# Routing of a mixture of experts moved into the slots of a preceding attention

**Profiler page.** How to read it: one execution, slowest core, us unless ns; L and a number is a source line. 1 busy time by engine, 2 the same in 40 slices (tenths; PEclk the granted TensorE clock), 3 DMA queues, 4 the chain that set the end, 5 groups by cost and what they waited for, 6 DMA issues and landing times. The chain is left out here.

```text
span 2162.9 us, 29477 instructions
## 1 busy us (share of the span) xinstructions
PE 2063.7 (95%) x10526; PEld 1746.3 (81%) x10526; DVE 1461.7 (68%) x2118; ACT 1097.6 (51%) x1993; POOL 814.1 (38%) x562
## 2 busy tenths in 40 slices
PE   7999999999999999999999999999999996748998
PEld 6888888888888888888888888888888885736776
DVE  5777677777767777877767777676667775682332
ACT  4555555565655555655555556555555553522333
POOL 1333333453333333533333335333333331153554
PEclk9999999999999999999999999999999999558999
DMA  4656555446555544466655554454444443733554
GB/s 134 148 123 146 127 123 126 117 117 165 126 144 122 121 118 119 104 159 146 146 123 127 127 122 117 110 146 111 111 112 111 111 98 91 263 99 79 98 98 77
DMA packets 248592, 268.31 MB, mean 124 GB/s; under 512 B 101560, under 2 KB 183480, under 8 KB 248448
## 3 DMA queue, kind: packets, MB, share of 16 engines
q1 hardware_dynamic: 238416, 243.45, 46.0%
q0 software_dynamic: 9888, 22.98, 5.1%
q10 hardware_dynamic: 144, 0.00, 0.0%
HBM read 114.21 MB, written 21.82 MB: 63 GB/s over the span
## 5 line engine op out<-in xcount | busy, mean ns | idle before, releaser
L410 POOL TENSOR_TENSOR pT_lo<-moved,pT_hi 128x512 fp32r<-128x512 f32 x252 | 327.7, 1312 | 647.6 <-ACT pT_hi L445 608.5
L481 ACT ACTIVATE probs<-ps_scores,neg_max 128x1024 f32<-128x1024 f32 x252 | 281.4, 1117 | 136.2 <-DVE neg_max L569 115.1
L569 DVE TENSOR_REDUCE neg_max<-ps_scores 128x1 f32<-128x1024 f32 x256 | 313.5, 1225 | 35.8 <-PE ps_scores L23 24.6
L576 DVE STREAM_TRANSPOSE blocks<-probs 128x1024 f32<-128x1024 f32 x252 | 311.3, 1235 | 0.0
L21 PE MATMUL ps_proj<-wvp_hi,ctxT_hi 128*128 128x256 f32 x1024 | 290.3, 283 | 8.3 <-DVE kT_second_lo L544 7.3
L445 ACT ACTIVATE pT_hi<-moved 128x512 fp32r<-128x512 f32 x504 | 277.0, 624 | 38.6 <-DMA moved<-blocks 35.3
L23 PE MATMUL ps_proj<-wvp_hi,ctxT_lo 128*128 128x256 f32 x1024 | 289.9, 283 | 0.0
L22 PE MATMUL ps_proj<-wvp_lo,ctxT_hi 128*128 128x256 f32 x1024 | 289.9, 283 | 0.0
L544 DVE TENSOR_TENSOR v_lo<-ps_proj,v_hi 128x256 fp32r<-128x256 f32 x256 | 106.1, 415 | 175.3 <-ACT v_hi L445 174.4
L21 PEld LDWEIGHTS ps_proj<-wvp_hi,ctxT_hi 128*128 128x128 f32 x1024 | 195.7, 191 | 18.9 <-DVE kT_second_lo L544 7.0
L21 PE MATMUL ps_oT<-pT_hi,v_hi 128*128 128x512 f32 x512 | 202.0, 394 | 2.7 <-DVE pT_lo L544 2.5
(11 more groups left out here) (220 smaller groups left out, 4396.4 us busy)
## 6 DMA issues: line engine op xcount, KB each, us to landing
moved<-blocks SPq DMA_DIRECT2D x1008, 128.0 KB, 2.4
wqk_raw<-in_L_xattn_Wk_dram SPq DMA_DIRECT2D x64, 256.0 KB, 3.4
wqk_raw<-in_L_xattn_Wq_dram SPq DMA_DIRECT2D x64, 256.0 KB, 3.1
wv_raw<-in_L_xattn_Wv_dram SPq DMA_DIRECT2D x32, 512.0 KB, 5.0
wo_raw<-in_L_xattn_Wo_dram SPq DMA_DIRECT2D x64, 256.0 KB, 2.6
w_raw<-_ffn_expert_gate_up_dram SPq DMA_DIRECT2D x32, 256.0 KB, 3.2
stage<-in_ctx_dram SPq DMA_DIRECT2D x96, 64.0 KB, 2.5
stage<-in_x_dram SPq DMA_DIRECT2D x4, 1024.0 KB, 6.0
```

What stands on the lines that cost most here:

```text
L410: nc.gpsimd.tensor_tensor(out, whole, high.bitcast(F32), ALU.subtract).then_inc(ready, 1)
L481: nc.scalar.activation(probs[:, i % 2] if n < N - 1 else last_probs[:, i], ps_scores[i % 2][:], ACT.Exp, bias=neg_max[:, ring, i:i + 1], a ...
L569: nc.vector.tensor_reduce(neg_max[:, ring, i:i + 1], ps_scores[i % 2][:], AX_X, ALU.max, negate=True).then_inc(max_ready, 1)
L576: nc.vector.transpose(blocks[:, :, i].rearrange("p c k j -> p k c j"), probs[:, i % 2].rearrange("p (k c j) -> p k c j", c=NB, j=BLK)).the ...
```

**Starting point.**

| what | value |
| --- | --- |
| time, median of 3 runs | 2165.11 us (2162.17 to 2165.26) |
| profiled execution, its own time | 2164.66 us |
| its span in the profile | 2162.9 us |
| TensorE (PE) busy | 2063.7 us, 95% |
| VectorE (DVE) busy | 1461.7 us, 68% |
| ScalarE (ACT) busy | 1097.6 us, 51% |
| GpSimd (POOL) busy | 814.1 us, 38% |
| DMA, mean | 124 GB/s |

**Reference program.**

```python
# x: (4, 512, 512), ctx: (4, 1024, 512); H, HD = 16, 128; 8 experts, top 2, inner width 256
def xattn(inputs_q, inputs_kv, Wq, Wk, Wv, Wo):
    q = (inputs_q @ Wq).reshape(b, sq, H, HD) * (1.0 / np.sqrt(HD))
    k = (inputs_kv @ Wk).reshape(b, skv, H, HD)
    v = (inputs_kv @ Wv).reshape(b, skv, H, HD)
    attn = softmax(einsum('bqhd,bkhd->bhqk', q, k))
    return einsum('bhqk,bkhd->bqhd', attn, v).reshape(b, sq, H * HD) @ Wo

def ffn(hs, router_gate, expert_gate_up, expert_down):
    probs = softmax(hs @ router_gate.T)
    scores, idx = top_k(probs, 2)
    scores = scores / sum(scores)
    for each token and each of its two experts e:
        inter = hs[token] @ expert_gate_up[e]
        h = inter[1::2] * silu(inter[0::2])
        out[token] += (h @ expert_down[e]) * score

x = x + tanh(g_xattn) * xattn(layernorm(x), ctx, Wq, Wk, Wv, Wo)
x = x + tanh(g_ffn) * ffn(layernorm(x), router_gate, expert_gate_up, expert_down)
```

**Change tried.** Attention, routing and experts become one program with one allocation. The rows of batches 0 to 2 are loaded again, normalized, scored, chosen, ranked and marked in slots 7 to 11 of the next batch, as further steps of the same lists. A pair's place is counted in virtual tiles, `expert * 2T + rank`, so that no size of an expert has to be known; the marks of a batch are added into `token_of`, and one product with `tile_of` at the end picks the 39 real tiles out of 128 virtual ones. The last batch is routed from `acc` when attention ends. Expert weights (24 units of two k-blocks) are laid over attention's buffers as those come free: loading starts in the last slot, and five low parts are made in the last two slots. The new work on the PE of the three early batches is in `turn_rows`, `logits_of`, `ranks` and `add_mark`. The expert tiles keep their steps. The code that forms the PREPARATION of a next batch is moved among slots 5 to 14. The core of the diff:

```diff
-def attention(nc, x, ctx_in, g_xattn, wq, wk, wv, wo, x2):
+def flamingo_block(nc, x, ctx_in, g_xattn, g_ffn, wq, wk, wv, wo, router, gate_up, down, out):
+    x2 = out
+    sums = out.rearrange("b s d -> (b s) d")
...
+            probs = over("probs", [P, 2, SK])
+            oT = over_halves("oT", [P, SQ])
+            woh = over_halves("woh", [P, D])
...
+            stage = over("stage", [P, 3, QT, D])
...
+        with ExitStack() as shared:
+            last_hT = over("last_hT", [P, QT, D])
+            last_h = over("last_h", [P, QT, D])
+            last_counts = over("last_counts", [P, D])
+
+        with ExitStack() as shared:
+            below_raw = over("below_raw", [P, SHARED])
+            w_raw = []
...
+        weights = sb("weights", [P, E, 2, KW, D], F32R)
...
+            5: [(("k", 0), [("flip", 0)])],
+            6: [(("k", 0), [("flip", 1)])],
+            12: [(("k", 0), [("flip", 2)])],
+            13: [(("k", 0), [("flip", 3)])],
+            14: [(("k", 0), [("flip", 4)]), (("t", 0), [("high", 0), ("high", 1), ("high", 2), ("low", 0), ("low", 1)]),
+                 (("q", 0), [("flip", 5), ("high", 3), ("low", 2)]), (("v", 2), [("high", 8), ("low", 3), ("low", 8)]),
                  (("v", 3), [("high", 9), ("low", 9)])],
...
+        ROUTING = {
+            7: [(("k", 0), [("h_stats", (0, 1))]), (("q", 0), [("h_stats", (2, 3))]), (("v", 2), [("h_aggr", 0)])],
+            8: [(("q", 0), [("h_std", 0)]), (("v", 2), [("h_rstd", 0), ("h_rows", (0, 1))])],
+            9: [(("k", 0), [("h_rows", (2, 3))]), (("t", 0), [("h_store", 0)]),
+                (("v", 0), [("h_turn", 0)]), (("pv", 0), [("logits", 0)]),
+                (("pv", 1), [("h_turn", 1)]), (("pv", 2), [("logits", 1)]),
+                (("pv", 3), [("h_turn", 2)]), (("q", 0), [("logits", 2)]),
+                (("pv", 4), [("h_turn", 3)]), (("pv", 6), [("logits", 3)])],
+            10: [(("norm", 0), [("counts", 0)]), (("k", 0), [("convert", 0), ("pick_first", 0)]),
+                 (("q", 0), [("pick_second", 0)]), (("wqk", 0), [("second_exp", 0)]), (("v", 2), [("gains", 0)]),
+                 (("pv", 6), [("ranks", 0)]), (("v", 3), [("ranks_read", 0)])],
+            11: [(("k", 0), [("place", 0)]),
+                 (("q", 0), [("mark", 0), ("mark", 1), ("mark", 2)]), (("pv", 4), [("add_mark", 0), ("add_mark", 1), ("add_mark", 2)]),
+                 (("v", 2), [("mark", 3), ("mark", 4), ("mark", 5)]), (("pv", 6), [("add_mark", 3), ("add_mark", 4), ("add_mark", 5)]),
+                 (("ot", 0), [("mark", 6), ("mark", 7)]), (("v", 3), [("add_mark", 6), ("add_mark", 7), ("fold", 0)])]}
+
+        WEIGHT_STEPS = {
+            N - 1: [(("pv", 4), [("w_high", 0), ("w_low", 0)]), (("ot", 0), [("w_high", 1), ("w_low", 1)])],
+            N: [(("pv", 0), [("w_high", 2), ("w_low", 2)]), (("pv", 3), [("w_high", 3), ("w_low", 3)]),
+                (("pv", 5), [("w_high", 4), ("w_low", 4)]), (("pv", 7), [("w_high", 5)])]}
+        LAST_W_LOW = 4
+
         def kinds(steps, *of):
             return [step for step in steps if step[0] in of]
...
+            for table, wanted in ((PREPARATION, next_batch(n)), (ROUTING, routed_batch(n))):
+                if wanted is not None:
+                    for before, added in table.get(n % H, []):
+                        place = steps.index(before)
+                        steps[place:place] = added
+            if n == 0:
+                steps.insert(steps.index(("v", 0)), ("router", 0))
+            if n in WEIGHT_STEPS:
+                for before, added in WEIGHT_STEPS[n]:
                     place = steps.index(before)
                     steps[place:place] = added
             return [(kind, i) for kind, i in steps if exists.get(kind, True)]
 
+        def unit_slices(u):
...
+            def load_rows(n):
+
+                c = routed_batch(n)
+                if next_batch(n) is not None:
+                    sp.wait_ge(xn_stored, 16 * next_batch(n))
+                else:
+                    sp.wait_ge(conv_low_dve, len(LOW_ON_DVE) * (B - 1))
+                    sp.wait_ge(conv_low_pool, len(LOW_ON_POOL) * (B - 1))
+                sp.wait_ge(acc_moved, 16 * (2 * c + 2))
+                sp.dma_start(xn, x2_v[c]).then_inc(hx_loaded, 16)
...
                 load_weights(n + 1)
+                if n == N - 1:
+
+                    sp.wait_ge(proj_done, units_before(N - 1))
+                    load_experts(0, 2)
                 load_wo(n)
-                if n >= H and n % H == LOOKBACK - 1:
+                if n == N - 1:
+                    load_experts(2, 3)
...
+            sp.wait_ge(scores_done, QT * N)
+            sp.wait_ge(blocks_moved, MOVED * (N - 1))
+            for parity in range(2):
+                sp.wait_ge(pT_low[parity], ST // 2 * (N - 1))
+            load_experts(3, 5)
+
+            sp.wait_ge(turned, ST)
+            sp.wait_ge(pv_done, ST * N)
+            load_experts(5, 8)
+            store_gains(B - 1)
+            tiles["sync"](sp)
...
+            make_counts(B - 1)
+            for u in range(LAST_W_LOW + 1, WEIGHT_UNITS):
+                if u not in UNITS_OF_DVE:
+                    w_low(u)
+            pool.wait_ge(h_stored, 16 * (B - 1))
+            pool.wait_ge(last_h_stored, 16)
+            pool.wait_ge(gains_stored, 16 * B)
+            tiles["gpsimd"](pool, slots_ready, experts_listed)
...
+            nc.scalar.activation(spare, eps, ACT.Sqrt).then_inc(table_swapped, 1)
+            for u in range(6, 9):
+                w_high(u)
+            h_std(B - 1)
+            act.wait_ge(out_bank_free, 1 + QT * N)
+            nc.scalar.dma_start(x2_v[B - 1], acc[:]).then_inc(acc_moved, 16)
+            act.wait_ge(counts_ready, B)
+            for t in range(QT):
+                act.wait_ge(hT_done, QT * (B - 1) + t + 1)
+                high(last_hT[:, t], turn_banks[t], hT_ready)
+            act.wait_ge(h_ready, QT * B)
+            nc.scalar.dma_start(h_v[B - 1], last_h[:]).then_inc(last_h_stored, 16)
+            for u in range(9, 14):
+                w_high(u)
+            second_exp(B - 1)
+            for u in range(14, WEIGHT_UNITS):
+                w_high(u)
+            tiles["scalar"](act)
 
...
+            def mark(c, i):
+                d, at, t = desk_of(c), i % CHOICES * QT + i // CHOICES, i // CHOICES
+                if i >= MARK_RING:
+                    dve.wait_ge(marks_used, MARKS * c + i - MARK_RING + 1)
+                nc.vector.tensor_scalar(d["in_tile"][:, i % MARK_RING], d["count"], d["tile"][:, at:at + 1], None,
+                                        ALU.is_equal).then_inc(marks_ready, 1)
+                nc.vector.tensor_scalar(d["in_row"][:, i % MARK_RING], d["count"], d["row"][:, at:at + 1],
+                                        d["token"][:, t:t + 1], ALU.is_equal, ALU.mult).then_inc(marks_ready, 1)
+
+            def fold(c):
+                dve.wait_ge(marks_used, MARKS * (c + 1))
+                nc.vector.tensor_tensor(token_of[:], token_of[:], route_banks(c)[1][:, 0:P], ALU.add).then_inc(folded, 1)
...
+            c, d = B - 1, last_desk
+            dve.wait_ge(out_bank_free, QT * N + 1)
+            h_stats(c, acc, QT - 1)
+            h_aggr(c)
+            convert(c)
+            h_rstd(c)
+            for t in range(QT):
+                h_row(c, last_h, acc, t)
+            for u in UNITS_OF_DVE:
+                w_low(u)
+            step(nc.vector.tensor_scalar(d["begins"], d["begins"], 0.0, None, ALU.is_ge))
+            step(nc.vector.tensor_scalar(d["lower"], d["lower"], 0.0, None, ALU.is_ge))
+            dve.wait_ge(acc_moved, 16 * 2 * B)
+            dve.wait_ge(logits_done, QT * B)
+            pick_first(c, ps_oT[:, 0:QT * E].rearrange("p (t e) -> p t e", t=QT))
+            pick_second(c)
+            gains(c)
+            read_ranks(c)
+            place(c)
+            for i in range(MARKS):
+                mark(c, i)
+            map_tiles(d)
+            fold(c)
+            list_slots(d)
+            list_experts(d)
+            tiles["vector"](dve)
 
...
+            def turn_rows(c, t, rows, bank):
+                pe.wait_ge(h_ready, QT * c + t + 1)
+                for k in range(KT):
+                    ins = pe.transpose(bank[:, k * P:(k + 1) * P], rows[:, t, k * P:(k + 1) * P], ident[:])
+                ins.then_inc(hT_done, 1)
+
+            def logits_of(c, t, turned_rows, out):
+                pe.wait_ge(hT_ready, QT * c + t + 1)
+                for k in range(KT):
+                    ins = pe.matmul(out, turned_rows[:, k * P:(k + 1) * P], rT[:, k], start=k == 0, stop=k == KT - 1)
+                ins.then_inc(logits_done, 1)
+
+            def ranks(c):
+                d, bank = desk_of(c), route_banks(c)[0]
+                picked = d["picked"].rearrange("p t e -> p (t e)")
+                pe.wait_ge(picked_ready, c + 1)
+                pe.wait_ge(earlier_ready, c + 1)
+                for s in range(QT):
```

(183 more changed lines are left out.)

1030 lines of the change are left out of this document (463 added, 567 removed).

**Effect.** The edit saved 0.9% of the run time.

The changed kernel takes 2143.8 us (median of 4 runs, 2143.25 to 2145.04) against 2163.64 us for the kernel before on the same chip: a ratio of 0.991, 95% interval 0.9893 to 0.9927. The forecast was 2140 us. The profiled execution spans 2141.6 us, 21.3 us less than the 2162.9 us of before.

What follows compares the result with a forecast made beforehand. Attention was taken as bound by TensorE, with the change attacking the 121 us gap after it. Sum: 2165 - 63 (gap) + 27 (TensorE work) + 9 (stalls) + 2 (drain) = 2140 us, range 2115 to 2168.

Steps and rivals of the forecast that it cites:

- the early start of the expert weights: Weight splitting in attention's last two slots: delays the drain by about 2 us; GpSimd still has 16 units left after attention.
- The bound: Attention is bound by TensorE, busy for whole stretches at full clock; the 121 us before the first gather are not.
- TensorE was nearly unused in the gap before: Between last accumulator update and first gather, 121 us, TensorE was said to be nearly unused, its clock falling to 0.50.
- The gap: From attention's last accumulator update to first expert gather: one batch's routing stays, 58 us, which is 63 us less.
- the lists of rows for the expert tiles: Slot lists at the end of the gap: ready some 8 us after GpSimd ends, itself about 50 us after attention.
- the norm, transposes and logits ahead of the choice of experts: First work of the last batch in the gap, on four token tiles: about 12 us, then the choice about 5 us.
- TensorE's own work: Added logits, rank and mark products and transposes inside attention: 9 us a batch, 27 us for three.
- Stalls: Small stalls in attention from VectorE, ScalarE and the single output bank: 3 us a batch, 9 us in all.
- The drain: End of attention: weight splitting in the last two slots delays it by about 2 us.
- The rival: Each of 15 routing slots stalls TensorE over 4 us through VectorE chains, giving 2190 us; slower was given 0.12.

**Why the prediction was right, and which terms were off.**

The main cause of the measured outcome, 2143.8 us against 2163.6, is an exchange. The stretch between attention's last update of `acc` and the first expert gather, called the gap below, fell from 120.8 to 54.4 us, and attention grew by 44.7 us, of which the routing of three batches inside it is 41.1. So 67% of what the gap gave went back into attention, because there TensorE has no idle time for the moved work to hide in: in a slot of attention without routing (one head, 27.85 us) it is busy for all 27.85.

Over half of the net gain hangs on the early start of the expert weights, which the forecast had only as a small cost and in the number of units still to split. With all weights loaded and split after attention the kernel took 2155.1 us against 2163.9, 8.8 us less, and not 19.8.

**The bound.** The forecast said that attention is bound by TensorE and the gap by other engines. The lengths of attention's slots show the first: steps on VectorE and ScalarE alone, the normalization in slots 7 and 8, cost nothing, and each slot with new TensorE work grew. That TensorE was nearly unused in the gap before was misread: it was busy for 63.4 of 120.8 us, at a granted clock of 0.52. A logits product took 0.43 us there and, at the full clock of attention, 0.25 us (16 in 4.0 us), so the moved work is also shorter; what its length had cost the gap was not run.

**The gap, 58 us forecast, 54.4 measured.** Right in size and in mechanism: one batch stays, and its chain of short VectorE operations is slowed while GpSimd makes low weight parts (the rest of each float32 weight after its high part): many of them are held, that is, last until GpSimd's instruction of 2.3 us ends. GpSimd was forecast to end about 50 us after attention and did after 47.4; the lists of rows for the expert tiles came 7.1 us later, forecast 8. One piece was not counted: the norm, transposes and logits ahead of the choice of experts were put at 12 us, and the choice began 19.7 us after the last update, because VectorE first made a low part of its own (2.5 us) and two operations of which each was held for 2.3 us. Two runs show what fills the gap. With GpSimd's sixteen low parts after attention left out, it was 30.0 us: operations of VectorE that had been held were some 27 us shorter, and 2.5 us came back as a wait for TensorE. With all weights loaded and split after attention it was 71.0 us. So of the 66.4 us saved, 16.6 come from starting the weights early, and the remaining 49.8 from the rest of the change, above all the three batches no longer routed there. How those 49.8 divide between the batches and the smaller things around them, such as the switch of program at the end of attention, was not run.

**TensorE's own work, 27 us forecast.** It was priced from the logits products in the old routing, 0.2 us at full clock. With 12 of 16 transposes and 12 of 16 logits products left out of each batch, slot 9, which holds them, fell by 2.9 us in the last routed batch while TensorE's recorded waits in it rose by 1.2; so its work fell by some 4.1 us a batch, which scales to an estimate of 5.5 us for all of them. Slot 10, in which eight rank products are all that TensorE has more, grew by 1.9 us without a wait, or 0.23 us a product. Slot 11 with eight mark products grew by 2.8 us apart from its wait. These make 10.2 us a batch, about 31 us for three, against 27: right in kind and a little low.

**Stalls, 9 us forecast.** TensorE's recorded waits are 1.9 us in slot 9 and 0.6 in slot 11, 7.5 us in three batches. With them and the above the sum is 38 us; the other 3 us of the 41.1 lie in slot 9 and in no recorded wait. The 1.4 us wait in slot 9 is a true stall: with the first transposition one step later each slot 9 was 1.4 us shorter. Work and stalls together were put at 36 us and measured 41.1.

**The drain, 2 us forecast, 4.3 measured.** The end of attention was to be delayed by the weight splitting in its last two slots, and this term was half of what was measured. The stretch from the last but one row-sum reciprocal to the last update took 15.7 us before, 19.9 in the changed kernel, 16.8 with all weights late and 17.5 with each of GpSimd's low parts made in two instructions. So the weight steps cost 3.1 us, most of it through the hold on VectorE: the two tiny operations held for 2.2 and 2.4 us in the changed kernel took 1.24 and 0.27 us with the halved instructions. The other 1.1 us are statistics of the last batch that now stand between the updates. The timelines of the changed kernel show the second of the two, between the last products over values and the updates:

```profile
1864.95 0.17 DVE L1106 RECIPROCAL row_inv<-row_sum 128x4 f32<-128x4 f32 x1
1865.11 4.74 POOL L706 TENSOR_TENSOR weights<-w_raw,weights 128x1024 fp32r<-128x1024 f32 x2
1865.15 2.40 DVE L1108 TENSOR_SCALAR row_gate<-row_inv,columns 128x4 f32<-128x4 f32 x1
1867.64 0.75 DVE L1117 SCALAR_TENSOR_TENSOR acc<-ps_proj,row_gate,acc 128x512 f32<-128x512 f32 x1
```

The RECIPROCAL is done when GpSimd's two instructions of 2.4 us start; the scaling of four columns, 0.23 us before, comes just behind their start and lasts as long as the first of them, and the updates wait for it.

**The rival.** The way to a slower kernel was a stall of over 4 us in each of the 15 slots with routing. It did not come: two of the five slots of a batch cost nothing, and one costs more than 4 us, mostly as work.

Three misses cancel in part, which is luck: the gap gave 3.4 us more than forecast (66.4 against 63), the slots cost 5.1 us more and the drain 2.3. The forecast of 2140 us was 3.8 us low.

**What to carry to other kernels.**

Work moved from a stretch that TensorE does not bound into one that it does is not hidden: price its TensorE instructions at full clock and pay them in full, and count on hiding only what the other engines do. Here the exchange was worth it, but not by much: with all weights loaded after attention, as in the kernel before, the gap fell by 49.8 us for three batches, 16.6 a batch, and a batch costs 13.7 us inside attention. Where a chain of tiny VectorE operations sets the end, look at what GpSimd runs beside it: each held operation lasts until GpSimd's instruction ends, 2.3 us here. Moving the GpSimd work out of such a chain helps only if what comes next does not wait for that work too; no run here moved it, only left it out or halved its instructions.

**What the runs showed of the hardware.**

A VectorE operation that reads SBUF can be held for the whole of a GpSimd instruction. Of the same chain, TENSOR_SCALAR on eight columns took 0.17 us with GpSimd idle, 1.18 us beside instructions of 1.23 us and 2.26 us beside instructions of 2.31 us. Not every kind was held, from DVE's timeline of the changed kernel while GpSimd's stream ran:

```profile
1905.23 0.19 DVE L993 TENSOR_TENSOR acc<-ps_proj,base 128x32 f32<-128x32 f32 x1
...
1905.66 1.87 DVE L1000 TENSOR_TENSOR acc<-acc 128x64 f32<-128x64 f32 x1
1907.56 0.22 DVE L1002 TENSOR_REDUCE acc<-acc 128x8 f32<-128x64 f32 x1
1907.82 1.95 DVE L1003 TENSOR_SCALAR acc<-acc 128x8 f32<-128x8 f32 x1
```

The TENSOR_TENSOR with one input in PSUM (0.19 us) and the TENSOR_REDUCE (0.22 us) pass; the one with both inputs in SBUF (1.87 us) and the TENSOR_SCALAR (1.95 us) do not. The Trainium skill, SBUF — State Buffer, section Who interferes with whom, states this as a lock on a port pair that VectorE and GpSimd share: held "for the whole instruction", with contention from `tensor_scalar` in its two-port mode and from `tensor_tensor` with two SBUF inputs, and never from `tensor_reduce`. These rows agree with it in all four cases.

With all expert weights loaded after attention, 14.7 MB (the weights' 12.6 and two stores of 1 MB) moved in about 40 us, some 370 GB/s, where I had expected 250.
